# The second batch's output projection in three 16-bit terms instead of fp32, in a cross-attention and feed-forward block

### What is the reference?

```python
def _L0_xattn_ref(tokens, context, Wq, Wk, Wv, Wo, bo):      # 16 heads of 16, context width 192
    Q = _split_heads(tokens @ Wq)
    K = _split_heads(context @ Wk)
    V = _split_heads(context @ Wv)
    scores = jnp.einsum('bhnd,bhmd->bhnm', Q, K) * SCALE
    attn = jax.nn.softmax(scores, axis=-1)
    out = jnp.einsum('bhnm,bhmd->bhnd', attn, V)
    b, h, n, d = out.shape
    out = out.transpose(0, 2, 1, 3).reshape(b, n, h * d)
    return out @ Wo + bo

def _L0_ffn_ref(x, w_gate, w_up, w_down):                    # weights dequantised by 1/127, hidden 768
    gate = jnp.einsum('bsd,hd->bsh', x, wg)
    up = jnp.einsum('bsd,hd->bsh', x, wu)
    h = jax.nn.silu(gate) * up
    return jnp.einsum('bsh,dh->bsd', h, wd)

x = x + _L0_xattn_ref(_layernorm(x), ctx_768, Wq, Wk, Wv, Wo, bo)    # x is 16 x 256 x 256
x = x + _L0_ffn_ref(_layernorm(x), w_gate, w_up, w_down)
```

### What was edited?

For the second batch, ScalarE copies the transposed attention output to fp16 (`ot_h`), VectorE makes the low half (`ot_l`), and TensorE sums three fp16 products with the halves of `16 Wo`. Pool makes these halves in three passes, before it loads the feed-forward weights. The second batch's residual multiplies by 1/16. The first batch's projection stays in fp32.

```diff
+WS = 16.0
-        ot = per_batch(sb, "ot", [P, DK, N], F32)
+        ot = sb("ot", [P, DK, N], F32)
+        ot_h = sb("ot_h", [P, DK, N], F16)
+        ot_l = sb("ot_l", [P, DK, N], F16)
+        wo_h = sb("wo_h", [P, DK, D], F16)
+        wo_l = sb("wo_l", [P, DK, D], F16)
+        wo_s = sb("wo_s", [P, DK, D], F32)
...
+            pool.wait_ge(w_loaded["o"], 16)
+            nc.gpsimd.tensor_scalar(wo_h[:], w_f["o"][:], WS, None, ALU.mult).then_inc(wo_hi, 1)
+            nc.gpsimd.tensor_scalar(wo_s[:], w_f["o"][:], WS, None, ALU.mult).then_inc(wo_scaled, 1)
+            pool.wait_ge(wo_hi, 1)
+            pool.wait_ge(wo_scaled, 1)
+            nc.gpsimd.tensor_tensor(wo_l[:], wo_s[:], wo_h[:], ALU.subtract).then_inc(wo_lo, 1)
             pool.wait_ge(q_stacked[0], 16 * 3)
             load_weights([w[:] for w in w16], w16_loaded, 16, q_stacked[1])
...
-                nc.vector.tensor_tensor(x1[:, tile, :], way_out(b, t), x1[:, tile, :], ALU.add).then_inc(res_done, 1)
+                nc.vector.scalar_tensor_tensor(out=x1[:, tile, :], in0=way_out(b, t), scalar=1.0 / WS, in1=x1[:, tile, :],
+                                               op0=ALU.mult, op1=ALU.add).then_inc(res_done, 1)
...
             hidden(0, 0)
+            for t in range(NT):
+                tile_low(ot_h, ot_l, 1, t, ot_copied, ot_lo)
...
             def copy_ot(b, t):
-                tile_high(ot[b], b, t, ot_ready, ot_copied)
+                tile_high(ot_h, b, t, ot_ready, ot_copied)
...
             def project_o(b, t):
-                pe.wait_ge(ot_copied, NT * b + t + 1)
-                pe.wait_ge(w_loaded["o"], 16)
-                for k in range(DK):
-                    last = nc.tensor.matmul(way_out(b, t), ot[b][:, k, P * t:P * (t + 1)], w_f["o"][:, k, :],
-                                            start=(k == 0), stop=(k == DK - 1))
+                if b == 0:
+                    pe.wait_ge(ot_copied, t + 1)
+                    pe.wait_ge(w_loaded["o"], 16)
+                    terms = [(ot, w_f["o"])]
+                else:
+                    pe.wait_ge(ot_lo, t + 1)
+                    pe.wait_ge(wo_lo, 1)
+                    terms = [(ot_h, wo_h), (ot_h, wo_l), (ot_l, wo_h)]
+                for n, (o, w) in enumerate(terms):
+                    for k in range(DK):
+                        last = nc.tensor.matmul(way_out(b, t), o[:, k, P * t:P * (t + 1)], w[:, k, :],
+                                                start=(n + k == 0), stop=(n == len(terms) - 1 and k == DK - 1))
                 last.then_inc(wo_ready, 1)
```

More of the change, by code:

```diff
@@ L178, in block_program @@
         back_ready, recip_done, normed = sem("back_ready"), sem("recip_done"), sem("normed")
-        ot_ready, ot_copied = sem("ot_ready"), sem("ot_copied")
+        ot_ready, ot_copied, ot_lo = sem("ot_ready"), sem("ot_copied"), sem("ot_lo")
+        wo_hi, wo_scaled, wo_lo = sem("wo_hi"), sem("wo_scaled"), sem("wo_lo")
         wo_ready, bo_added, res_done = sem("wo_ready"), sem("bo_added"), sem("res_done")
@@ L659, in _ @@
                     act.wait_ge(ot_ready, NT)
-                    nc.scalar.activation(ot[0][:].rearrange("p k t -> p (k t)"), bank(FIRST_OUT_BANK),
+                    nc.scalar.activation(ot[:].rearrange("p k t -> p (k t)"), bank(FIRST_OUT_BANK),
                                          ACT.Copy).then_inc(ot_copied, NT)
```

### What does the profiler show before the change?

How to read it: one execution, slowest core, us unless ns; L and a number is a source line. 1 busy time by engine, 2 the same in 40 slices (tenths; PEclk the granted TensorE clock), 3 DMA queues, 4 the chain that set the end, 5 groups by cost and what they waited for, 6 DMA issues and landing times.

```text
span 76.8 us, 1568 instructions; the slowest of 8 cores (76.4 to 76.8 us)
## 1 busy us (share of the span) xinstructions
PE 67.3 (88%) x587; PEld 45.5 (59%) x587; DVE 50.9 (66%) x114; ACT 40.3 (52%) x80; POOL 28.8 (37%) x39
## 2 busy tenths in 40 slices
PE   1999999979968999999998999979999699999700
PEld 1998878846723434335444553539888378988200
DVE  4425458652889888988999969454566962685710
ACT  0800352350447987888778857694634182456200
POOL 5933006302200009999999943000033654000000
PEclk9999999999999999999999999999999999999999
DMA  0699983334379600599200000000000000040022
GB/s 0 201 237 272 245 124 100 101 98 135 127 34 156 218 10 0 35 163 196 29 0 0 13 0 0 0 0 0 9 0 0 0 0 0 0 137 9 0 74 72
DMA packets 5672, 5.36 MB, mean 70 GB/s; under 512 B 544, under 2 KB 4768, under 8 KB 5664
## 3 DMA queue, kind: packets, MB, share of 16 engines
q1 hardware_dynamic: 4000, 3.48, 16.5%
q0 software_dynamic: 1328, 1.18, 12.5%
q10 hardware_dynamic: 336, 0.59, 2.9%
HBM read 4.33 MB, written 0.52 MB: 63 GB/s over the span
## 4 chain that ended last, share of the span: by engine, by line
PE 65%; DVE 17%; ACT 6%; issue 4%; POOL 2%; DVEq 0%; POOLq 0%; ACTq 0%
PE banks L899 11%; PE banks L921 8%; PE banks L758 7%; PE banks L830 7%; PE banks L913 6%; DVE neg_max L422 5%; PE banks L716 5%; PE banks L727 5%; PE banks L739 5%; PE banks L869 3%; PE banks L772 3%; DVE largest L438 2%; DVE xn L382 2%; DVE stats L357 2%; PE banks L775 1%
## 5 line engine op out<-in xcount | busy, mean ns | idle before, releaser
L422 DVE TENSOR_REDUCE neg_max<-banks 128x2 f16<-128x512 f32 x32 | 20.5, 690 | 4.3 <-PE banks L758 4.1
L610 ACT ACTIVATE probs<-banks 128x1024 f32<-128x1024 f32 x16 | 16.3, 1019 | 0.5 <-PE banks L792 0.5
L758 PE MATMUL banks<-k_stack,q_stack 64*128 64x256 f16 x64 | 10.6, 273 | 1.6 <-DVE neg_max L422 1.0
L792 PE MATMUL banks<-q_aug,k_stack 64*128 64x256 f16 x64 | 10.6, 274 | 0.0
L604 ACT ACTIVATE q_aug<-banks 128x256 f16<-128x256 f32 x16 | 6.1, 384 | 8.2 <-PE banks L775 8.1
L899 PE MATMUL banks<-xt_h,w 128*128 128x256 f16 x48 | 9.2, 273 | 0.5 <-DVE xt_l L464 0.5
L830 PE MATMUL banks<-probs,v_pad 128*32 128x256 f32 x128 | 9.2, 387 | 0.0
L899 PE MATMUL banks<-xt_l,w 128*128 128x256 f16 x48 | 9.2, 273 | 0.0
L758 PEld LDWEIGHTS banks<-k_stack,q_stack 64*128 64x128 f16 x64 | 3.4, 94 | 9.0 <-DVE neg_max L422 7.2
L635 ACT ACTIVATE probs<-banks 128x256 f32<-128x256 f32 x12 | 4.6, 381 | 6.1 <-PE banks L899 5.5
L496 DVE SCALAR_TENSOR_TENSOR probs<-banks,probs 128x256 f32<-128x256 f32 x12 | 5.0, 419 | 4.1 <-ACT probs L635 4.0
(11 more groups left out here) (80 smaller groups left out, 109.6 us busy)
## 6 DMA issues: line engine op xcount, KB each, us to landing
x<-in_x SPq DMA_DIRECT2D x2, 256.0 KB, 5.9
out<-x SPq DMA_DIRECT2D x4, 128.0 KB, 2.3
ctx_f<-in_ctx_t ACTq DMA_DIRECT2D x2, 192.0 KB, 6.2
w<-in_wg POOLq DMA_DIRECT2D x1, 384.0 KB, 7.3
w<-in_wu POOLq DMA_DIRECT2D x1, 384.0 KB, 6.6
w<-in_wd POOLq DMA_DIRECT2D x1, 384.0 KB, 8.4
wq_f<-in_wq SPq DMA_DIRECT2D x1, 256.0 KB, 6.1
wo_f<-in_wo SPq DMA_DIRECT2D x1, 256.0 KB, 8.1
```

The lines of the kernel that those rows point to most:

```text
L422: nc.vector.tensor_reduce(neg_max[s % NEG_MAXES][:, :, HALF * e], bank(MAX_BANK[e]).rearrange("q (h k) -> q h k", h=NT), AXX, ALU.max, neg ...
L610: nc.scalar.activation(probs[b][:, p].rearrange("k e j q -> k e (j q)"), banks[:, first:first + 2, :], ACT.Exp).then_inc(pair_exp, 1)
L758: last = nc.tensor.matmul(bank(MAX_BANK[e])[:, N * h:N * (h + 1)], q_stack[b][half(e), column(b, p), P * h:P * (h + 1)], k_stack[b][half(e ...
L792: last = nc.tensor.matmul(bank(SCORE_BANK[s % 2] + e)[:, N * k:N * (k + 1)], k_stack[b][half(e), column(b, p), P * k:P * (k + 1)], q_aug[s ...
```

### How fast was the old version?

| what | before |
| --- | --- |
| median of 3 runs (lowest to highest) | 79.3 us (79.14 to 79.46) |
| the profiled execution's own time | 78.83 us |
| its span, slowest core (all cores) | 76.8 us (76.4 to 76.8) |
| granted TensorE clock, slowest core | 1.000 |
| PE / DVE / ACT / POOL busy | 88 / 66 / 52 / 37% |
| chain that ended last: PE / DVE / ACT | 65 / 17 / 6% |
| L869, output projection, all 16 instructions | 379 ns each at the median |
| L388, low half of 128x256 out of PSUM | two in 0.75 us |
| L344, Pool's subtraction of 128x256 | 677 ns each |
| `wo` load | issued at 2.6 us, landed 8.1 us later |

### What happened to the run time?

The kernel now needs 0.56% less time.

| what | before | after |
| --- | --- | --- |
| median of 10 runs each (lowest to highest) | 79.3 us (79.14 to 79.61) | 78.88 us (78.61 to 79.32) |
| ratio to before, 95% interval | | 0.9944 [0.9922, 0.9967] |
| the profiled execution's own time | 78.83 us | 78.87 us |
| its span, slowest core (all cores) | 76.8 us (76.4 to 76.8) | 77.1 us (75.7 to 77.1) |
| first projection product to the second norm's transposes, all cores | 4.91 us | 4.62 to 4.63 us |

The kernel is 0.56% faster, 0.42 us by the medians. The profiled execution after happens to be on a core that began late: its first keys product had to wait for its weights (8.17 us against 7.65 us in the profile before), so every later row stands 0.52 us later for that reason alone. Stretches within a core are what to compare: from the first keys product to the projection both kernels take 47.65 to 47.73 us on every core.

A forecast was written before the change was run, and what follows sets the result against it. It took TensorE to bound this feed-forward part until the second batch's norm, where it waits for VectorE. Of 0.42 us saved, 0.22 arrives and the added passes are hidden: 79.3 less 0.22, about 79.1 us, between 78.6 and 79.5.

The forecast's parts named there:

- the likeliest outcome it gave: Whole kernel: time within 0.5% of before, chance 0.57, against 0.28 for faster by over 0.5% and 0.15 for slower.
- TensorE saves 0.42 us: Second batch's output projection: twelve 16-bit products take about 1.31 us instead of 1.73 for eight fp32 instructions.
- Only the first tile's share arrives: Second batch's norm: VectorE's chain starts with tile 0's residual and moves only by the first tile's 0.22 us.
- back to back: VectorE's chain from tile 0's residual at 56.44 to xn was taken as its own work without waits.
- The first tile's 0.22 us is the gain, and 0.20 us becomes idle: Of TensorE's 0.42 us, 0.22 reaches the end; 0.20 adds to its 0.40 us idle before the second norm's transposes.
- VectorE's low passes fit into its idle time: Before the second batch's projection: two low halves, about 0.37 us each, fit VectorE's idle 0.89 and 0.62 us.
- Pool's split, 3 to 4 us, costs nothing: Three Pool passes over 128x512, 3 to 4 us, hide in its 4.64 us idle until 18.79.
- The way to slower, low halves that come late: Low halves behind ScalarE's copies make TensorE and the residual wait about 0.7 us, giving 79.8 us; slower had chance 0.15.

### Why the prediction held, and which terms of it did not

The measured gain of 0.42 us has two causes of about equal size. The output projection's shorter products bring 0.28 us inside the span, and three added instructions on Pool, with their waits, bring 0.20 to 0.27 us outside it. The sum, 0.48 to 0.55 us, lies in the measured interval (79.3 times 0.0033 to 0.0078, 0.26 to 0.62 us); the slowest core's beginning scatters more than that: its first keys product starts between 7.44 and 8.42 us in the ten profiled executions. The prediction, 79.1 us with 78.6 to 79.5, held 78.88 us, but it knew only the first cause. Its range, 0.4 us to either side of its figure or more, was wide enough for the second without naming it, and that is luck; the likeliest outcome it gave, within 0.5% of before, did not come, as the time fell by 0.56%.

- *TensorE saves 0.42 us, twelve 16-bit products at 0.109 us instead of eight fp32 instructions at 0.22.* Right: 1.31 us instead of 1.73. An fp32 product of 256 columns costs two such instructions, 0.43 us, four times the 16-bit one; the Trainium skill, "FP8 and Floating Point Precision", section "TensorE Precision Notes", says that true fp32 takes four passes, and the trace agrees.
- *Only the first tile's share arrives, as VectorE's residual, statistics and norm follow on it back to back.* The mechanism holds. With one term instead of three, TensorE was 0.86 us shorter still and 0.44 us arrived, the rest was idle time ahead of the second norm's transposes. With only the first tile in 16-bit terms the stretch from the projection to these transposes went from 4.91 to 4.70 us, with only the second to 4.84, although TensorE saves the same in both.
- *The first tile's 0.22 us is the gain, and 0.20 us becomes idle.* This term was mis-sized: 0.28 us arrived and 0.13 became idle. The step that failed is "back to back" for the kernel before. There the second residual started at 57.30, right when TensorE finished all eight instructions at 57.28; VectorE had not set that start. The full saving therefore counted until VectorE's own work took over, and the second residual moved from 1.93 to 1.66 us after the projection's start, 0.27, not 0.22. The chain of waits before showed it: it held all eight instructions and the second residual, and not the first. The missing part shows by itself with only the second tile in 16-bit terms: the first residual stays at 1.07 us, and the second still moves from 1.93 to 1.87. The chain behind the residuals is not VectorE's alone either: it passes through Pool's `rstd`, 0.70 us before and 0.71 after, which changed nothing here.
- *VectorE's low passes fit into its idle time.* Right: with these passes alone added to the kernel before, the first residual still came 1.07 us after the projection's start, and no change of the time could be told from noise (0.9992 [0.9966, 1.0017]).
- *Pool's split, 3 to 4 us, costs nothing.* It took 4.14 us (1.50, 1.49 and 1.15), more than the estimate, and barely fitted: of a wait of 4.64 us 0.18 us was left on the profiled core and none was listed on three others; the load behind it started no later (10.95 to 11.14 us after its core's first keys product, 10.97 to 11.14 before). "It costs nothing" missed the other side. Added alone to the kernel before, it left every stretch in the span as it was, and the time went from 79.29 to 79.01 us, 0.9971 [0.9943, 0.9999]. Three memsets of 128x2 in its place did the same, 0.9964 [0.9944, 0.9983]; its tiles and semaphores alone changed nothing that could be told from noise, 0.9999 [0.997, 1.0028]. The time beyond the slowest core's span fell from 2.07 to 1.80 us with the split and from 2.08 to 1.82 with the memsets. With the products back in fp32 and the rest of the change kept, the kernel ran at 0.9963 [0.9946, 0.998] of before. How three instructions shorten the time there stays open; what the traces show with it is a packet of instructions that moves from behind the last instruction to 11 us ahead of it.
- *The way to slower, low halves that come late.* It did not occur: TensorE's twelve products followed the gate products without a gap.

### What carries over to other kernels?

Before a shortened product is counted, follow the chain from its end to the engine that waits: the share that arrives is that of the piece this engine starts on, and the chain of waits says whether that is the first piece or the last. When a kernel of some 80 us changes by a few tenths, set the run's time less the slowest core's span beside the stretches within the span. Here about half of the gain was there: putting the products back showed it, and a control with the same instruction count and no work placed it on Pool's instructions. And look for DMA packets behind the last instruction too, before a higher count within the span is read as more packets.

### What was not expected of the hardware?

Three more instructions on Pool, even memsets of 0.1 us each, shortened the time outside the first and last instruction by 0.20 to 0.27 us on average, in six kernels with the split and one with the memsets; no single run of these seven, 1.76 to 1.93 us, reaches the shortest without them, 2.01 us. With it an 8 KB packet of instructions on queue q14 moved from 1.6 to 1.9 us behind the last instruction to 10.5 to 11.4 us ahead of it, where the engines still work. The Trainium skill, "Runtime: NRT & Kernel Launch", section "Instruction fetch mechanics", says that an engine's sequencer drives a DMA queue of its own to fetch the next piece of its program while it executes the current one, and that the cost of crossing a block's end is mostly hidden. The trace agrees with the fetching ahead: in the kernel before, two packets of 8 KB come between 35 and 45 us, amid the work. Whether the cost of the third, where it comes behind all work, is the 0.20 to 0.27 us, no run here tests; what waits for what at the end stays open.

Pool's scaling of 128x512 in fp32 took 1.50 us with an fp16 result and 1.49 with an fp32 one, its subtraction of the same size 1.15 us.
